# Sorting the middle chunks of a two-layer mixture-of-experts by expert instead of by expert group

### What does this kernel compute?

```python
scores = sigmoid(xf @ router_weight.T); s_choice = scores + router_bias
sg = s_choice.reshape(T, 4, 4)
_, gidx = top_k(top_k(sg, 2)[0].sum(-1), 2)           # the 2 best groups
masked = where(gmask[:, :, None], sg, -1e9).reshape(T, 16)
_, topk_idx = top_k(masked, 4)                        # the 4 best experts in them
w = take_along_axis(scores, topk_idx, axis=1)
w = w / (w.sum(-1, keepdims=True) + 1e-20) * 2.5
combine = zeros((T, 16)).at[arange(T)[:, None], topk_idx].add(w)
...
# out = sum over e of combine[:, e] * ((silu(x @ Wg[e].T) * (x @ Wu[e].T)) @ Wd[e].T)
```

### What does the change do?

Chunks 1 and 2 (12 and 8 blocks) are sorted by expert: 16 lists, each row scattered 4 times without its shares, one unit per sorted pair, 64 and 48 sorted blocks. Their results are gathered 4 times per row and weighted on VectorE when they are added. Chunks 0 and 3 stay sorted by group. GpSimd waits for the landing of every four scatters (except in chunk 0), and for the landing of each entry's gathers before the next entry's (except in the last chunk). The own pairs of chunk c+2 run inside chunk c, and scatter 2 comes before gather 0, scatter 3 before gather 1.

```diff
+PACE = 4
-MOVES = (("scatter", 0), ("scatter", 1), ("gather", 0), ("scatter", 2), ("gather", 1), ("scatter", 3), ("gather", 2), ("gather", 3))
+MOVES = (("scatter", 0), ("scatter", 1), ("scatter", 2), ("gather", 0), ("scatter", 3), ("gather", 1), ("gather", 2), ("gather", 3))
+BY_GROUP, BY_EXPERT = Sorting(GROUPS, E1 // GROUPS, GROUP_K, 2), Sorting(E1, 1, 4, 1)   # lists, members, k, entry
+SORTED = (BY_GROUP, BY_EXPERT, BY_EXPERT, BY_GROUP)
 class Flow:
-            late = own(c + 1) if 1 <= c < len(chunks) - 1 else []
+            late = own(c + 2) if c + 2 < len(chunks) else []
             for j in range(rooms[c] // 2):
-                self.order += [("sorted", c, j)] + late[2 * j:2 * j + 2]
+                self.order += [("sorted", c, j)]
+                if j >= 4:
+                    self.order += late[2 * (j - 4):2 * (j - 4) + 2]
-        self.turn_at = [-1 if i < 2 else self.first_unit[i - 1] + 1 if not self.is_own[i - 1] else self.last_unit[i - 2]
+        self.turn_at = [-1 if i < 2 else self.first_unit[i - 1] + 1 if self.last_unit[i - 1] > self.first_unit[i - 1] else self.last_unit[i - 2]
 def scatter(c):
                 for n in range(*chunks[c]):
-                    for k in range(GROUP_K):
+                    for k in range(sorting[c].k):
+                        if c > 0 and sent > 0 and sent % PACE == 0:
+                            pool.wait_ge(scattered[c], 16 * sent)
+                        sent += 1
 def gather(c):
+                    if c < len(chunks) - 1 and first > chunks[c][0]:
+                        pool.wait_ge(gathered[(g - 1) % RING], 16 * top_k * ((g - 1) // RING + 1))
 def hidden_values(u):
+                if flow.order[i][1] in single:
+                    dve.tensor_tensor(gated[h % 2][:], gated[h % 2][:], up, ALU.mult).then_inc(valued, 1)
+                    return
 def combine(g):
+                for k in range(by.k):
...
+                        last = dve.scalar_tensor_tensor(rows[:, 0, :], got[:, k, :], weight[:, first, k:k + 1], rows[:, 0, :], ALU.mult, ALU.add)
+def combine1(c, entry):
+    wait, apart = ((16, 2.4), (6, 2.4), (9, 2.8), (7, 2.2))[c]
+    return wait + math.ceil(apart * (entry + 1))
```

More of the change, by code:

```diff
@@ L12 @@
 import math
+from dataclasses import dataclass
 from contextlib import ExitStack
@@ L68, with rooms, width @@
 GROUPS, GROUP_K = 4, 2
+@dataclass
+class Sorting:
+    lists: int
+    members: int
+    k: int
+    entry: int
+    def rooms(self, chunk):
+        return most_blocks((chunk[1] - chunk[0]) * P, self.k, self.lists)
+    def width(self):
+        return ROW if self.members > 1 else D
+BY_GROUP, BY_EXPERT = Sorting(GROUPS, E1 // GROUPS, GROUP_K, 2), Sorting(E1, 1, 4, 1)
+SORTED = (BY_GROUP, BY_EXPERT, BY_EXPERT, BY_GROUP)
 ROW = D + E1
@@ L978, in __init__ @@
         self.last_own = [max(i for i, item in enumerate(self.order) if item[:2] == ("own", c)) for c in range(len(chunks))]
-        self.units = [(i, j) for i, own in enumerate(self.is_own) for j in range(1 if own else members)]
+        self.units = [(i, j) for i, own in enumerate(self.is_own) for j in range(1 if own else members[self.order[i][1]])]
         self.first_unit = [self.units.index((i, 0)) for i in range(len(self.order))]
-        self.last_unit = [self.first_unit[i] + (0 if own else members - 1) for i, own in enumerate(self.is_own)]
+        self.last_unit = [self.first_unit[i] + (0 if own else members[self.order[i][1]] - 1) for i, own in enumerate(self.is_own)]
         self.hiddens = [sum(not self.is_own[i] for i, _ in self.units[:u]) for u in range(len(self.units))]
-        self.turn_at = [-1 if i < 2 else self.first_unit[i - 1] + 1 if not self.is_own[i - 1] else self.last_unit[i - 2]
+        self.turn_at = [-1 if i < 2 else self.first_unit[i - 1] + 1 if self.last_unit[i - 1] > self.first_unit[i - 1] else self.last_unit[i - 2]
                         for i in range(len(self.order))]
@@ L997, in hidden, with sorted_phase @@
         return unit if unit is not None and not self.is_own[unit[0]] else None
-def grouped_phase(core, experts, top_k, chunks, moves, out):
+def sorted_phase(core, experts, chunks, sorting, moves, combine_step, out):
     nc, d = core.nc, core.dram
     name = "e1_"
-    members = experts // GROUPS
+    top_k = BY_EXPERT.k
     counts = [high - low for low, high in chunks]
-    rooms = [most_blocks(count * P, GROUP_K, GROUPS) for count in counts]
-    count, room = max(counts), max(rooms)
-    flow = Flow(chunks, rooms, members)
-    total = len(flow.units) + 3
-    groups = [(c, first) for c, (low, high) in enumerate(chunks) for first in range(low, high, 2)]
+    rooms = [by.rooms(chunk) for by, chunk in zip(sorting, chunks)]
+    flow = Flow(chunks, rooms, [by.members for by in sorting])
+    total = len(flow.units) + 3
+    entries = [(c, first) for c, (low, high) in enumerate(chunks) for first in range(low, high, sorting[c].entry)]
+    grouped = [c for c, by in enumerate(sorting) if by.members > 1]
+    single = [c for c, by in enumerate(sorting) if by.members == 1]
+    count, room = max(counts), max(rooms)
+    group_count, group_room = max(counts[c] for c in grouped), max(rooms[c] for c in grouped)
+    lists = max(by.lists * n for by, n in zip(sorting, counts))
+    at_member = experts // GROUPS
+    picks = [sum(sorting[flow.order[i][1]].members > 1 for i in flow.of_move[:x]) for x in range(len(flow.of_move) + 1)]
+    rounds = [sum(sorting[c].k - 1 for c, _ in entries[:g]) for g in range(len(entries))]
     LOADS, STORES = 4, 2
@@ L1029, in grouped_phase @@
         y = [sb(f"y{i}", [P, 2, D]) for i in range(STORES)]
[L1030 to L1034, removed]
-        pick_ = [sb(f"pick{i}", [P, count, GROUPS]) for i in range(4)]
@@ L1036, in grouped_phase @@
[L1036 to L1039, removed]
@@ L1040, in grouped_phase @@
-        starts = sb("starts", [P, count])
[L1041 to L1046, removed]
+        yg = [xn[:, top_k * i:top_k * (i + 1), 0:D] for i in range(RING)]
@@ new lines, in sorted_phase @@
+        comb_, scores_, rank_, restart_ = (sb(n, [P, count, experts]) for n in ("comb", "scores", "rank", "restart"))
+        work = sb("work", [P, max(4 * count * experts, experts * max(rooms[c] for c in single))])
+        vals_, above_, equal_, sel_ = (
+            work[:, i * count * experts:(i + 1) * count * experts].rearrange("p (b e) -> p b e", e=experts) for i in range(4))
+        restart_l_ = [sb(f"restart_l{c}", [P, by.lists, counts[c]]) for c, by in enumerate(sorting)]
+        pick_ = [sb(f"pick{i}", [P, count, GROUPS]) for i in range(4)]
@@ new lines, in sorted_phase @@
+        wins, kept_ = sb("wins", [P, BLOCKS, GROUPS]), sb("kept", [P, count, GROUPS])
+        sel_bf_ = sb("sel_bf", [P, lists], BF16)
+        top_, tally_ = sb("top", [P, count, 8]), sb("tally", [P, count])
+        ends_, both_ = sb("ends", [P, group_count, GROUP_K]), sb("both", [P, group_count])
+        nblk_, cum_, base_, ones = (sb(n, [P, experts]) for n in ("nblk", "cum", "base", "ones"))
+        starts = sb("starts", [P, count])
+        reached = sb("reached", [P, group_room, GROUPS + 1])
@@ L1047, in grouped_phase @@
+        in_group = [sb(f"in_group{i}", [P, group_room, GROUPS]) for i in range(2)]
+        row_of = sb("row_of", [P, BLOCKS, top_k], mybir.dt.int32)
+        weight = sb("weight", [P, BLOCKS, top_k])
+        list_f = sb("list_f", [1, room])
+        list_at = [sb(f"list_at{c}", [1, rooms[c]], mybir.dt.int32) for c in range(len(chunks))]
+        one_share, share = sb("one_share", [P, 2, at_member, GROUPS]), [sb(f"share{i}", [P, 2, at_member]) for i in range(2)]
         st = sb("st", [P, CH, DVE_BN])
@@ L1051, in grouped_phase @@
         p_lg = p_small[:, 0:2 * experts]
-        p_rank_, p_tot_ = (p_small[:, at:at + GROUPS * count] for at in (2 * experts, 2 * experts + GROUPS * count))
+        p_rank_, p_tot_ = (p_small[:, at:at + lists] for at in (2 * experts, 2 * experts + lists))
+        burst = [99, 8] + [0] * (len(chunks) - 2)
+        chosen_in = [6 if by.members > 1 else 10 + math.ceil(n / 6) for by, n in zip(sorting, counts)]
         norm = core.norm
@@ L1076, in grouped_phase @@
         combine_at = {}
-        for g, (c, first) in enumerate(groups):
-            combine_at[g] = flow.chunk_end[c] + 7 + math.ceil(2.3 * ((first - chunks[c][0]) // 2 + 1))
+        for g, (c, first) in enumerate(entries):
+            combine_at[g] = flow.chunk_end[c] + combine_step(c, (first - chunks[c][0]) // sorting[c].entry)
         block = ctx.enter_context(nc.Block())
@@ L1091, in load @@
                 if j == 0:
-                    sp.wait_ge(scattered[c], 16 * counts[c] * GROUP_K)
+                    sp.wait_ge(scattered[c], 16 * counts[c] * sorting[c].k)
                 if x >= LOADS:
                     sp.wait_ge(turned, flow.of_move[x - LOADS] + 1)
-                    sp.wait_ge(picked, x - LOADS + 1)
```

(184 more changed lines are left out.)

21 lines of the change are left out of this document (12 added, 9 removed).

### What did one profiled run look like?

One profiled execution on the slowest core, in us unless ns is written; L12 is line 12 of the kernel. 1 busy time (PEld: TensorE's weight loads), 2 busy tenths in 40 slices (PEclk: granted clock), 3 DMA queues, 4 the chain that ended last, 5 costly groups with the idle time before them and its releaser, 6 DMA issues. The chain is left out here.

```text
span 1803.0 us, 40591 instructions
## 1 busy us (share of the span) xinstructions
PE 1551.7 (86%) x15079; PEld 1375.5 (76%) x15110; DVE 1057.6 (59%) x2352; ACT 749.5 (42%) x1301; POOL 504.9 (28%) x437
## 2 busy tenths in 40 slices
PE   7979989999999978698826888888579999999994
PEld 6868877887888867598724666766479989999994
DVE  5636556456457467455755777777646466457452
ACT  4424334343344333255423766666123343343331
POOL 4044211211210014334662333333032232024031
PEclk9989999999999988699967998898569999999997
DMA  7215613313411032356730000000723223223222
GB/s 253 105 54 188 220 50 105 132 61 106 142 56 64 1 121 105 101 170 202 224 121 5 1 1 2 0 0 2 279 82 96 89 85 108 76 79 118 82 90 71
DMA packets 105931, 173.51 MB, mean 96 GB/s; under 512 B 11168, under 2 KB 78880, under 8 KB 104864
## 3 DMA queue, kind: packets, MB, share of 16 engines
q1 hardware_dynamic: 89296, 130.04, 21.7%
q0 software_dynamic: 14016, 40.39, 6.9%
q10 hardware_dynamic: 2448, 0.61, 0.2%
HBM read 87.51 MB, written 83.49 MB: 95 GB/s over the span
## 5 line engine op out<-in xcount | busy, mean ns | idle before, releaser
L116 PE MATMUL e_p_gu<-e_w_hi,e_xt_hi 128*128 (+1 forms) x868 | 255.6, 294 | 8.1 <-DVE e_xt_lo L679 6.2
L116 PE MATMUL e_p_gu<-e_w_lo,e_xt_hi 128*128 (+1 forms) x868 | 249.7, 288 | 0.0
L116 PE MATMUL e_p_gu<-e_w_hi,e_xt_lo 128*128 (+1 forms) x868 | 249.6, 288 | 0.0
L1260 DVE SCALAR_TENSOR_TENSOR e_gated<-e_gated,e_share,e_p_gu 128x128 f32<-128x128 f32 x320 | 96.9, 344 | 174.2 <-ACT e_gated L1184 170.0
L116 PEld LDWEIGHTS e_p_gu<-e_w_hi,e_xt_hi 128*128 128x128 f32 x868 | 170.0, 196 | 9.3 <-issue 7.3
L116 PEld LDWEIGHTS e_p_gu<-e_w_lo,e_xt_hi 128*128 128x128 f32 x868 | 170.6, 197 | 0.0
L116 PEld LDWEIGHTS e_p_gu<-e_w_hi,e_xt_lo 128*128 128x128 f32 x868 | 170.5, 196 | 0.0
L1184 ACT ACTIVATE e_gated<-e_p_gu 128x256 f32<-128x256 f32 x160 | 61.2, 384 | 236.1 <-PE e_p_gu L116 235.2
L116 PE MATMUL e_p_y<-e_w_hi,e_hid_hi 128*128 (+1 forms) x434 | 143.0, 329 | 1.1 <-DVE e_hid_lo L696 0.8
L1160 POOL DMA_INDIRECT e_xn<-results,e_row_of x64 | 66.4, 1037 | 227.8 <-issue 180.8
L116 PE MATMUL e_p_y<-e_w_lo,e_hid_hi 128*128 (+1 forms) x434 | 123.9, 286 | 0.0
(11 more groups left out here) (329 smaller groups left out, 4357.1 us busy)
## 6 DMA issues: line engine op xcount, KB each, us to landing
results<-e_y SPq DMA_DIRECT2D x81, 256.0 KB, 2.2
e_moved<-rows SPq DMA_DIRECT2D x40, 272.0 KB, 2.9
pa_x<-in_x SPq DMA_DIRECT2D x7, 1536.0 KB, 6.6
e_moved<-rows SPq DMA_DIRECT2D x41, 256.0 KB, 3.4
w_qk_in<-in_we SPq DMA_DIRECT2D x24, 384.0 KB, 6.3
we_parts<-w_qk_in SPq DMA_DIRECT2D x24, 384.0 KB, 2.3
we_parts<-a_e_lo SPq DMA_DIRECT2D x24, 384.0 KB, 2.4
rows<-a_zero SPq DMA_DIRECT2D x8, 1088.0 KB, 6.0
```

The source lines that it names most:

```text
L116: mm = eng.matmul(out, lhs[a], rhs[b], start=start and n == 0, stop=stop and n == len(terms) - 1, skip_group_check=skip)
L1260: last = dve.scalar_tensor_tensor(gated[h % 2][:, b, :], gated[h % 2][:, b, :], share[x % 2][:, b, j:j + 1], up[:, b, :], ALU.mult, ALU.mult)
```

### How fast was the old version?

| what | value |
|---|---|
| median of 3 runs (lowest, highest) | 1799.28 us (1792.14, 1801.31) |
| profiled execution: its time, span | 1804.82 us, 1803.0 us |
| mean granted TensorE clock | 0.921 |
| second mixture, from its first turn to the end | 1273.6 to 1803.0 us |
| TensorE busy from 1360 to 1780 us | 0.91 to 0.97 of each 60 us, clock 0.97 to 1.00 |
| last matmul to the end | about 23 us |

### What was predicted before the run?

TensorE bounds the kernel before; after, a DMA round trip was to set each middle step. 1799 + 81 (steps) + 10 (scatters) + 5 (end) + 9 (traffic, clock) gave about 1904 us, range 1840 to 1985 us.

### What happened to the run time?

The kernel now needs 8.5% more time.

The change makes the kernel slower: 1948.31 us (1940.19 to 1962.13, 10 runs) against 1798.31 us (1792.14 to 1801.9, 10 runs) before, a ratio of 1.0846 with a 95% interval of 1.0816 to 1.0875. The profiled execution has a span of 1939.9 us against 1803.0, 136.9 us more, at a mean granted clock of 0.871 against 0.921.

What follows compares the result with a forecast made beforehand.

Steps and rivals of the forecast that it cites:

- A step is a DMA round trip and not the 3.3 us of TensorE's work: Middle chunks: load(x+5) issues only behind store(x), so each one-unit step contains a whole DMA round trip, not TensorE's 3.3 us.
- The step takes 5.95 us: Middle chunks, round trip: 1.57 us turn to result copy, 0.41 register read, 1.07 to load issue, 2.9 landing.
- The 56 steps cost 81 us more than the 24 pairs before, and 9 us for a lower clock and traffic: Middle chunks: 56 sorted pairs take 333 us against 252 for 24 pairs; lower clock or slower loads add 9 us.
- The awaited scatters cost 10 us before chunk 1, the awaited gathers 5 us at the end: Chunk 1's 48 scatters may outlast chunk 0's matrix work, 10 us; paced gathers and chunk 2's late combines lengthen the end, 5 us.
- The other side, 1747 us if loads run ahead: Middle: loads run ahead, steps take 3.3 us, saving 67 us less 15 at the edges; chance of over 0.5% faster 0.11.

### Why was the prediction right, and where its sizes were off?

The main cause of the slowdown is the order in which SyncE issues DMAs. The load of pair x+5 stands behind the store of pair x, which waits for the result of pair x. Before, each pair of blocks in the two middle chunks passed through four experts, one unit each; that left several units of lead, and TensorE waited for no load there. Sorted by expert a pair is one unit, which leaves none, and nearly every step holds a DMA round trip: 7.28 us a step. With the stores of these two chunks issued three loads later and nothing else changed, the changed kernel took 1775.29 us in place of 1948.31, and the same matmuls of the middle 193 us in place of 380.

The forecast was 105 us more than before; 150 were measured. Direction and mechanism were right; the length of a step was too short.

- *A step is a DMA round trip and not the 3.3 us of TensorE's work*: right. In the trace after, each result copy releases a store, the load behind it, the turn of that load's rows and the next result; TensorE waited for loads 47 times, 105.4 us in all. With the stores issued three loads later it waited once, 3.0 us, and results came at a median of 3.17 us.
- *The step takes 5.95 us*: the term that was mis-sized; it took 7.28. From the result copy to the load's issue (1.07 us) and from there to the next turn (2.96 against a landing of 2.9) it was right. The stretch from the turn to the result copy was 3.25 us, not 1.98 (1.57 read from a step of the kernel before, 0.41 for a register read). That sum came from rows of a TensorE that never waits: full clock, and the hidden turn starting 0.44 us after the turn began. Behind a wait for a load the hidden turn started 1.28 us after it, and the granted clock of the middle was 0.74. With unused matmuls that keep TensorE busy during the load (clock 0.93) the stretch was 2.56 us, so about 0.69 us of the miss is the clock; the other 0.58 we put down to the lost overlap, which no run removes by itself.
- *The 56 steps cost 81 us more than the 24 pairs before, and 9 us for a lower clock and traffic*: the two chunks, with the four pairs that are only turned and routed and that moved to chunk 0, cost 126.6 us more. The 9 us, which no row gave, named the right kind of cost but were too small: 56 x 1.33 = 74 us above the 81 would be 155. It was less because eight results came without a full round trip each, the first five of chunk 1 and the last three of chunk 2: together they took 26.4 us in place of 8 x 7.28 = 58.2. That leaves 123 us.
- *The awaited scatters cost 10 us before chunk 1, the awaited gathers 5 us at the end*: about right in sum, not in place. Without GpSimd's awaiting the changed kernel took 1929.9 us, 18 less. In the profiles chunk 0 became 3.7 us shorter by it (TensorE had waited 2.5 us there for the first load of chunk 1, until the last scatter had landed), the tail 11.3.
- *The other side, 1747 us if loads run ahead*: loads did not run ahead in the changed kernel. Once the order was changed they did: 1775.29 us with awaiting, 1732.19 us without it. In the latter, chunk 0 and the middle together took 75.4 us less than before, where this rival had named 67 us for the middle. So the sorting by expert pays; the queue order hid it.

The Trainium skill, "TensorE: Matmul & The Clock Gate", section "HAM oscillation — how this bites in real kernels", tells of a matmul loop that waits for a DMA at every tile and falls back to the slow clock each time. The trace agrees: 0.74 in the middle of the changed kernel, 0.97 in the same work with the loads issued ahead of the stores. The clock is not what to mend first here: raising it to 0.93 with unused matmuls, without removing the wait, left the time where it was, 1952.15 us.

The Trainium skill, "DMA: Bandwidth & Descriptors", section "Rules for kernel authors", advises to issue a DMA early and wait for it late. The runs agree, with 173 us between the two orders: the four load buffers were there all the time, but the load's place behind a store in SyncE's queue kept them from being used.

### What carries over to other kernels?

When a tile's work shrinks, count again how many tiles ahead each DMA is issued, and what stands before it in the same queue: a load behind a store that waits for the newest result has no lead, however many buffers it has. Durations read from a busy engine were too short for a loop in which that engine waits (1.98 us against 3.25): price its part of such a loop from rows in which it waits, at the lower clock and without the overlap. A regrouping that loses may still be right: look for the wait that it uncovered before dropping it.

### What did the runs show of the hardware?

- The granted clock fell to 0.74 in a stage in which TensorE waited for a load 47 times, 2.2 us on average. Some of its steps ran at the lower of the two levels, 1.2 GHz, with the matmuls of a down product 0.21 us apart and a turn of 1.12 us; others at 2.4 GHz, with 0.12 and 0.66 us.
- Keeping TensorE busy with unused matmuls brought the clock back to 0.93 and shortened the step by only 0.22 us, from 7.28 to 7.06. The hidden turn started 1.28 us after the turn at either clock.
- 256 KB loads landed at a median of 2.9 us at 111 GB/s of total traffic, 3.3 us at 218 GB/s, and 3.8 us at 235 GB/s, when the indirect transfers were not awaited. With lead, the later landings did not lengthen the middle: the last of these has the shortest, 186.3 us, and is the fastest kernel.
